# Seam between layer 0 and layer 1 of a four-layer graph network: late blocks transposed before the value rows, masks between the value copies, exponentials read from PSUM and bounded afterwards

### What is the reference?

```python
h = jnp.maximum(_layernorm(x), 0.0)
x = x + L0(h, adj)      # chunked softmax attention, 4 heads, output projection, +h, layernorm
h = jnp.maximum(_layernorm(x), 0.0)
x = x + L1(h, adj)      # below
...
def L1(h, adj, W, a):
    Wh = h @ W
    e = Wh @ a[:D] + swapaxes(Wh @ a[D:], 1, 2)
    e = where(e > 0, e, 0.2 * e)
    alpha = softmax(where(adj > 0, e, -inf), axis=-1)
    return elu(alpha @ Wh)
```

### Which lines change?

- End of layer 0: the reciprocal deviation of blocks 0 to 3 comes from ScalarE (Ln, Exp) in place of GpSimd's power; GpSimd keeps only the shift. VectorE scales part 14 before the residual of blocks 0 to 3. The chain for the largest adjacency value (amax) moves behind the late blocks on TensorE and VectorE. ScalarE puts the late blocks' deviations between the early norms.
- TensorE in layer 1: 4 dummy products before and 2 after the first transposes (before: 3 behind the value rows); the second piece is transposed ahead of the value rows of blocks 0 to 3, which are split in two pairs.
- ScalarE: masks 3 to 7 stand one each between the value copies; before, masks 1 to 5 stood ahead of layer 1's exponentials and 6 and 7 among the copies.
- Exponentials: ScalarE reads s from PSUM with the bias -0.8 max d, and VectorE takes the minimum with exp(80) behind it; before, VectorE shifted and clamped s first and ScalarE's exponential came last.

```diff
             early = slice(0, T // 2)
             pool.wait_ge(S["var_ready"], VAR_EARLY)
-            pool.tensor_scalar(shift1[:], mv[:, early, 0], -1.0, None, ALU.mult)
-            link(pool.tensor_scalar(rstd[:, early], mv[:, early, 1], LN_EPS, None, ALU.add))
-            link(pool.tensor_tensor(rstd[:, early], rstd[:, early], minus_half[:, early], ALU.pow))
+            link(pool.tensor_scalar(shift1[:], mv[:, early, 0], -1.0, None, ALU.mult))
+            pool.wait_ge(S["isd_ready"], ISD_EARLY)
             pool.tensor_tensor(shift1[:], shift1[:], rstd[:, early], ALU.mult).then_inc(S["isd_pool"], 1)
...
# TensorE, end of layer 0: the amax_b product moves behind the late output products
-                pe.wait_ge(S["amax_row"], 1)
-                mm(slot[1][:, 0:1], ones[0:1, :], amax[0:1, 1:2], start=True, stop=True).then_inc(S["amax_b"], 1)
...
                     last.then_inc(S["o0_psum"], 1)
+                pe.wait_ge(S["amax_row"], 1)
+                mm(slot[1][:, 0:1], ones[0:1, :], amax[0:1, 1:2], start=True, stop=True).then_inc(S["amax_b"], 1)
...
# TensorE, layer 1
+                keep_clock(acc[:, 1, 0:P], WARM1_BEFORE)      # 4
                 piece_transposed1(0)
+                keep_clock(acc[:, 1, 0:P], WARM1_AFTER)       # 2
                 pe.wait_ge(S["wa_ready"], 1)
                 d_term(0)
                 s_term(0)
+                piece_transposed1(1)
                 pe.wait_ge(S["o0_read"], 2)
-                values(PIECES1[0])
-                keep_clock(acc[:, 1, 0:P], WARM1_FIRST)       # 3
-                piece_transposed1(1)
+                values(PIECES1[0][0:2])
                 d_term(1)
                 pe.wait_ge(S["o0_read"], 3)
                 piece_transposed1(2)
                 s_term(1)
                 d_term(2)
                 s_term(2)
+                values(PIECES1[0][2:4])
                 pe.wait_ge(S["adjf"], 1)
                 values(PIECES1[1])
-                pe.wait_ge(S["dmax1_ready"], 1)
+                pe.wait_ge(S["nb1_ready"], 1)
                 values(PIECES1[2]).then_inc(S["v1_psum"], 1)
                 keep_clock(acc[:, 0, 0:P], WARM1)
...
# ScalarE, layer 1
-                act.wait_ge(S["s1_shifted"], 1)
-                go(tB[:, 0:HALF], tA[:, 0:HALF], ACT.Exp, scale=-(1 - ALPHA)).then_inc(S["r1_ready"], 1)
+                act.wait_ge(S["nb1_ready"], 1)
+                for i in range(NH):
+                    cs = slice(i * HALF, (i + 1) * HALF)
+                    act.wait_ge(S["s1_psum"], 2 * i + 1)
+                    go(tA[:, cs], slot[2][:, cs], ACT.Exp, scale=-(1 - ALPHA),
+                       bias=dmax1[:, 4:5]).then_inc(S["e1_raw"], 1)
                 act.wait_ge(S["dm1_ready"], 1)
                 go(c1, dm1, ACT.Exp, scale=1 - ALPHA)
                 go(d1, dm1, ACT.Exp, scale=ALPHA).then_inc(S["c1_ready"], 1)
-                act.wait_ge(S["s1_shifted"], 2)
-                go(tB[:, HALF:N], tA[:, HALF:N], ACT.Exp, scale=-(1 - ALPHA)).then_inc(S["r1_ready"], 1)
...
                     go(v1[:, c, 0:P], view[:, c, 0:P], ACT.Copy, scale=d1[:, c:c + 1]).then_inc(S["v1_ready"], 1)
-                    if c in (3, 7):
-                        edge_masks([6 + (3, 7).index(c)])
+                    if 2 <= c < T - 1:
+                        edge_masks([c + 1])
...
# ScalarE, order of calls behind layer 0
             edge_masks(range(0, 1))
-            early_norm1()
+            inverse_deviation(slice(0, T // 2), VAR_EARLY)
+            act.wait_ge(S["isd_pool"], 1)
+            early_norm1(0)
+            early_norm1(1)
             late_deviation(1, VAR_LATE)
+            early_norm1(2)
+            early_norm1(3).then_inc(S["early_ready"], 1)
             late_deviation(2, VAR_LATE + 1)
             piece_transposed1(0)
+            late_deviation(1, VAR_LATE + 2)
             edge_masks(range(1, 2))
-            late_deviation(1, VAR_LATE + 2)
-            edge_masks(range(2, 3))
             late_deviation(2, VAR_LATE + 3)
             piece_transposed1(1)
-            edge_masks(range(3, 4))
             piece_transposed1(2)
-            edge_masks(range(4, 6))
+            edge_masks(range(2, 3))
             layer1()
...
# VectorE, end of layer 0
+                scale(CHUNKS0 - 2)
                 scale_and_add(0)
-                scale(CHUNKS0 - 2)
-                norm_stats(0, xs)
+                block_stats(0, xs)
+                scale_last(1)
+                scale_last(2)
+                half_stats(0)
...
                 v.tensor_reduce(amax[0:1, 1:2], slot[1][0:1, 0:P], AX.X, ALU.max).then_inc(S["amax_row"], 1)
-                scale_last(1)
-                scale_last(2)
-                v.wait_ge(S["amax_b"], 1)
-                (three small operations on amax, now behind the first maximum)
...
# VectorE, layer 1: shift(i) becomes
-                    v.tensor_scalar(tA[:, cs], slot[2][:, cs], dmax1[:, 3:4], -100.0, ALU.add,
-                                    ALU.max).then_inc(S["s1_shifted"], 1)
+                    v.wait_ge(S["e1_raw"], i + 1)
+                    v.tensor_scalar(tB[:, cs], tA[:, cs], R_MOST, None, ALU.min).then_inc(S["r1_ready"], 1)
...
+                v.tensor_scalar(dmax1[:, 4:5], dmax1[:, 3:4], -(1 - ALPHA), None, ALU.mult).then_inc(S["nb1_ready"], 1)
```

More of the change, by code:

```diff
@@ L33 @@
 BIG = 1e38
+R_MOST = float(np.exp(80.0))
 FLOOR = -1e30
@@ L60 @@
 WARM1 = 9
-WARM1_FIRST = 3
+WARM1_BEFORE, WARM1_AFTER = 4, 2
 COPY_LAG, T_LAG, VALUES_LAG = 2, 1, 1
@@ L74 @@
 ROW_TILE = 32
+ISD_EARLY = 4
 VAR_RESIDUAL, VAR_EARLY, VAR_LATE, VAR_2, VAR_3 = 3, 4, 5, 9, 11
@@ L240, in build @@
         eps = sb("eps", [P, 2])
-        dmax1 = sb("dmax1", [P, len(PIECES1) + 1])
+        dmax1 = sb("dmax1", [P, len(PIECES1) + 2])
         shift1 = sb("shift1", [P, T // 2])
@@ L1020, in late_deviation, with early_norm1 @@
                 inverse_deviation(slice(PIECES1[k][0], PIECES1[k][-1] + 1), var)
[L1022 to L1028, removed]
+            def early_norm1(b):
+                return go(hx[:, block_at(b)], xs[:, block_at(b)], ACT.Identity, scale=rstd[:, b:b + 1],
+                          bias=shift1[:, b:b + 1])
             def keys0(i):
@@ L1584, in layer0 @@
                         v.tensor_reduce(amax[:, 0:1], largest[:], AX.X, ALU.max).then_inc(S["amax_t"], 1)
+                scale(CHUNKS0 - 2)
                 scale_and_add(0)
-                scale(CHUNKS0 - 2)
-                norm_stats(0, xs)
+                block_stats(0, xs)
+                scale_last(1)
+                scale_last(2)
+                half_stats(0)
+                isds["isd_ready"] += 1
                 isds["isd_pool"] += 1
@@ L1590, in layer0 @@
                 v.tensor_reduce(amax[0:1, 1:2], slot[1][0:1, 0:P], AX.X, ALU.max).then_inc(S["amax_row"], 1)
-                scale_last(1)
-                scale_last(2)
-                v.wait_ge(S["amax_b"], 1)
-                link(v.tensor_scalar(amax[:, 2:3], slot[1][:, 0:1], 0.0, PRIOR_EPS, ALU.max, ALU.add))
-                link(v.reciprocal(amax[:, 3:4], amax[:, 2:3]))
-                v.tensor_scalar(amax[:, 4:5], amax[:, 3:4], PRIOR_EPS, None, ALU.mult).then_inc(S["adjf"], 1)
                 v.wait_ge(S["o0_psum"], 2)
@@ L1610, in layer0, with factors_bounded @@
                 v.tensor_reduce(dmax1[:, 0:1], piece_at(0), AX.X, ALU.max)
+                v.wait_ge(S["amax_b"], 1)
+                link(v.tensor_scalar(amax[:, 2:3], slot[1][:, 0:1], 0.0, PRIOR_EPS, ALU.max, ALU.add))
+                link(v.reciprocal(amax[:, 3:4], amax[:, 2:3]))
+                v.tensor_scalar(amax[:, 4:5], amax[:, 3:4], PRIOR_EPS, None, ALU.mult).then_inc(S["adjf"], 1)
             def layer1():
-                def shift(i):
+                def factors_bounded(i):
                     cs = slice(i * HALF, (i + 1) * HALF)
-                    v.wait_ge(S["s1_psum"], 2 * i + 1)
-                    v.tensor_scalar(tA[:, cs], slot[2][:, cs], dmax1[:, 3:4], -100.0, ALU.add,
-                                    ALU.max).then_inc(S["s1_shifted"], 1)
+                    v.wait_ge(S["e1_raw"], i + 1)
+                    v.tensor_scalar(tB[:, cs], tA[:, cs], R_MOST, None, ALU.min).then_inc(S["r1_ready"], 1)
                 for k in (1, 2):
@@ L1626, in layer1 @@
                 link(last)
-                last = v.tensor_reduce(dmax1[:, 3:4], dmax1[:, 0:3], AX.X, ALU.max).then_inc(S["dmax1_ready"], 1)
-                v.wait_ge(S["dmax1_ready"], 1)
-                shift(0)
+                link(v.tensor_reduce(dmax1[:, 3:4], dmax1[:, 0:3], AX.X, ALU.max))
+                v.tensor_scalar(dmax1[:, 4:5], dmax1[:, 3:4], -(1 - ALPHA), None, ALU.mult).then_inc(S["nb1_ready"], 1)
+                factors_bounded(0)
                 v.wait_ge(S["v1_psum"], 1)
@@ L1632, in layer1 @@
                 v.tensor_scalar(dm1, view[:, :, P], dmax1[:, 3:4], None, ALU.subtract).then_inc(S["dm1_ready"], 1)
-                shift(1)
+                factors_bounded(1)
```

### Where does the old version spend its time?

The page is one execution under the profiler, slowest core; times in us unless marked ns, Lnnn a source line. Parts: engine busy times, 40 slices in busy tenths (PEclk is TensorE's granted clock), DMA queues, the critical chain, the costliest instruction groups (busy, mean ns, idle before and its releaser), DMA issues.

```text
span 278.1 us, 5290 instructions; the slowest of 8 cores (275.5 to 278.1 us)
## 1 busy us (share of the span) xinstructions
PE 249.8 (90%) x2009; PEld 136.6 (49%) x2009; DVE 235.7 (85%) x447; ACT 213.9 (77%) x320; POOL 142.5 (51%) x102
## 2 busy tenths in 40 slices
PE   3999999999969899899999999999994796889885
PEld 3442222332245789567677777777661221122223
DVE  3499999999985796879988899999759979989953
ACT  3489797968775998866999988888447999689911
POOL 5001332110044001099999999997201799769940
PEclk9999999999997999999999999999999569597999
DMA  4999000000000200014410000000000000000002
GB/s 119 247 344 285 18 4 0 2 0 0 4 0 0 75 2 2 2 62 111 144 62 2 0 2 2 0 4 4 2 0 0 0 2 0 0 2 0 1 0 78
DMA packets 3913, 11.02 MB, mean 40 GB/s; under 512 B 688, under 2 KB 944, under 8 KB 3888
## 3 DMA queue, kind: packets, MB, share of 16 engines
q1 hardware_dynamic: 3600, 10.16, 11.8%
q10 hardware_dynamic: 288, 0.53, 0.9%
HBM read 10.16 MB, written 0.52 MB: 38 GB/s over the span
## 4 chain that ended last, share of the span: by engine, by line
PE 67%; DVE 21%; ACT 5%; issue 4%; DMA 1%; POOL 0%; DVEq 0%; ACTq 0%
PE psum L523 11%; PE acc L960 9%; PE acc L806 7%; PE psum L784 6%; PE acc L662 6%; PE psum L636 4%; DVE ring L1821 4%; PE psum L769 3%; PE acc L769 3%; PE psum L646 2%; PE acc L953 2%; DVE ring L1474 2%; DVE tiles L1821 2%; DVE tC L1484 1%; PE psum L597 1%
## 5 line engine op out<-in xcount | busy, mean ns | idle before, releaser
L509 POOL TENSOR_TENSOR tiles<-tiles,edge 128x1024 f32<-128x1024 f32 x20 | 47.0, 2394 | 24.1 <-ACT tiles L1254 24.1
L458 POOL TENSOR_TENSOR xs<-xs,tC 128x512 f32<-128x512 f32 x9 | 11.6, 1290 | 61.9 <-DVE tC L1484 61.9
L1670 DVE CUSTOM_DVE_ANT_0 ring<-psum,maskB 128x1024 f32<-128x1024 f32 x32 | 38.9, 1217 | 0.0
L1068 ACT ACTIVATE ring<-psum 128x1024 f32<-128x1024 f32 x32 | 31.2, 1022 | 8.7 <-PE psum L646 7.4
L473 POOL TENSOR_SCALAR maskB<-v 128x1024 bf16<-128x1024 int32 x8 | 29.0, 3637 | 15.9 <-DVE hn L1347 8.1
L1165 ACT ACTIVATE ring<-ring,small 128x1024 f32<-128x1024 f32 x32 | 36.8, 1149 | 0.2 <-DVE small L1670 0.2
L960 PE MATMUL acc<-tiles,v 128*32 128x512 f32 x128 | 34.9, 690 | 1.2 <-POOL tiles L509 1.2
L523 PE MATMUL psum<-ident,ring 128*128 128x128 f32 x256 | 33.6, 273 | 0.0
L523 PEld LDWEIGHTS psum<-ident,ring 128*128 128x128 f32 x256 | 29.3, 140 | 5.6 <-issue 1.9
L1821 DVE SCALAR_TENSOR_TENSOR ring<-psum,vn,edge 128x1024 f32<-128x1024 f32 x24 | 29.1, 1276 | 2.8 <-issue 1.4
L960 PE MATMUL acc<-ring,v 128*32 128x512 f32 x96 | 28.0, 753 | 1.0 <-DVE hT L1821 1.0
(11 more groups left out here) (299 smaller groups left out, 653.2 us busy)
## 6 DMA issues: line engine op xcount, KB each, us to landing
edge<-in_adjT SPq DMA_DIRECT2D x8, 512.0 KB, 11.7
v<-in_adj SPq DMA_DIRECT2D x8, 512.0 KB, 4.1
xin<-in_x SPq DMA_DIRECT2D x2, 256.0 KB, 3.6
rows<-in_rows ACTq DMA_DIRECT2D x1, 512.0 KB, 8.4
out<-xs SPq DMA_DIRECT2D x2, 256.0 KB, 2.1
wT<-in_matrices SPq DMA_DIRECT2D x1, 320.0 KB, 13.8
wT<-in_matrices SPq DMA_DIRECT2D x1, 256.0 KB, 5.6
w<-in_L_gnn_W SPq DMA_DIRECT2D x2, 64.0 KB, 14.0
```

The costliest lines, as they stand in the source:

```text
L509: pool.tensor_tensor(tile, tile, edge[:, n % T, :], ALU.mult).then_inc(S["p3_pool"], 1)
L1068: go(ring[:, u % RING, :], slot[slot0(u)], ACT.Exp, scale=SCALE).then_inc(S["e0_done"], 1)
L1670: v.tensor_tensor_reduce(out=ring[:, w % RING, :], in0=slot[1 - w % 2], in1=maskB[:, w // H0, :], scale=-SCALE, scalar=-FLOOR, op0=ALU.add ...
```

### What were the times without the change?

| | before |
|---|---|
| median of 3 runs | 279.69 us (279.55 to 280.27) |
| profiled execution | 279.87 us |
| its span, slowest core (7) | 278.1 us |
| PE busy | 249.8 us (90%) |
| DVE busy | 235.7 us (85%) |
| ACT busy | 213.9 us (77%) |
| POOL busy | 142.5 us (51%) |
| granted TensorE clock, cores | 0.957 to 0.968 |

### Faster or slower?

The kernel needs nearly the same time, 0.44% less.

Timed beside the kernel before, the changed kernel took 0.9956 of its time (95% interval 0.9935 to 0.9977): medians of 279.91 us (20 runs) against 281.07 us (20 runs). By the ratio, the 279.69 us of the first three runs become 278.5 us, 1.2 us less. The execution that was profiled took 278.15 us (before 279.87), and its slowest core is core 2 with 276.4 us (before core 7 with 278.1). Ratios leave out the executions in which one die of the chip ran over 1% longer than the other at a lower granted clock, or that took over 1.5% more than the fastest of the same kernel.

The account below looks back on a forecast made before the run. It took a chain of hand-overs, not a full engine, as the bound, with ScalarE becoming the limit. Gains of 0.9 + 1.1 = 2.0 us, less about 0.2 for small operations, gave 279.7 - 1.8 = 277.9 us, between 276.4 and 279.7.

Parts of the forecast that it names:

- Faster, about 1.8 us: Whole kernel: 279.7 - 1.8 = 277.9 us; faster by over 0.3% with chance 0.70, within 0.3% with 0.20.
- The clock is worth about 1.7 us on the d and s products: TensorE, start of layer 1: first d and s products save about 1.7 us if the dummies hold the clock.
- The late variances start about 1 us earlier: VectorE, end of layer 0: late blocks' variances start about 1 us earlier, as amax, waited on for 0.90 us, leaves its path.
- The first weight tile about 3 us earlier, about 2 with the clock lost: Layer 1: first weight tile about 3 us before its 94.24 us, about 2 us even with the clock lost.
- The edge logarithms 0.9 us earlier: ScalarE, layer 1: edge logarithms start only about 0.9 us before 98.01, since masks 3 to 7 stand among the copies.
- ScalarE becomes the limit: Layer 1: ScalarE's 1.10 us wait for products goes; second exponential, at 113.37, comes 0.9 + 1.1 = 2.0 us earlier.
- the terms of the sum: Layer 1's second exponential: 0.9 us from earlier edge logarithms plus 1.1 us from ScalarE's vanished wait, 2.0 us together.
- The other side: TensorE loses the clock ahead of layer 2's projections: TensorE idles over 2 us, projections at half clock cost about 1.8 us; with later masks 280.7 us; slower had chance 0.10.

### Why was the prediction right in direction and wrong in its account?

The main cause of the measured outcome is TensorE's clock at the products that open layer 1, the d and s terms of blocks 0 to 3. In the kernel before, four of eight cores fell from 2.4 to 1.2 GHz (granted clock 0.58 to 0.60 in the window of 83.5 to 87.5 us, 1.00 on the others) while they ran them, behind two idle times of 1.25 and 0.78 us, and reached layer 2 1.6 us later than the others, counted from VectorE's last clip of layer 0, as are all starts below. The six dummy products of the change stand in both gaps: TensorE idles 1.09 us ahead of the transposes, where without them it would be 2.26, and 0.33 us behind them, and all cores stay at 1.00. With these dummies alone added to the kernel before, it took 0.9929 (0.9892 to 0.9965) of its time; the full change takes 0.9956 (0.9935 to 0.9977); the full change without them takes 1.005 (1.0013 to 1.0086), and all eight cores lose the clock. The rest of the change gains nothing: with it a core reaches layer 2's first row maximum at 50.6 us, and a core of the kernel before that kept its clock at 50.5.

The steps of the prediction that failed are two. It took the path of the slowest core, with the clock lost, for the path of the kernel: four of eight cores had kept the clock and gained nothing. And it had the edge logarithms come 0.9 us earlier, where they came 0.0 us earlier than on a core that had lost the clock and 1.7 us later than on one that had kept it.

The Trainium skill, TensorE: Matmul & The Clock Gate, Part 1, says that the gate follows how busy the PE has been recently and calls the number of slow products variable from run to run. The traces agree, even between the cores of one execution: the same instructions, with the same idle times of 1.25 and 0.78 us, took 1.09 us on one core and 1.79 us on another.

Step by step:

- **Faster, about 1.8 us.** Right in direction; it was 1.2 us by the ratio and 1.7 us in the profiled pair. The median of 279.91 us lies above the range's 279.7; the kernel before, timed beside it, was at 281.07 us and no longer at 279.69, since the three runs behind that number all fell into the faster of its two groups (ten of 20 executions at 279.5 to 280.3 us, eight at 281.9 to 282.3). By the ratio the forecast of 277.9 us is off by 0.6 us.
- **The clock is worth about 1.7 us on the d and s products.** The size was right (1.6 to 1.7 us at the first weight tile), but I read it off the slowest core and took it for a gain on all. Four cores had nothing to gain, so the mean span of the eight fell only from 276.8 to 275.8 us.
- **The late variances start about 1 us earlier.** Mis-sized: they start 0.5 us earlier (5.5 us, 6.0 before). The early scaling set GpSimd's addition going beside VectorE's residual of blocks 0 to 3, which then took 2.15 us, not 1.13; with these two steps of VectorE back in their old order it took 1.13 again and the variances still started at 5.5.
- **The first weight tile about 3 us earlier, about 2 with the clock lost.** On a core that had lost the clock it was 2.9 us earlier, on one that had kept it 1.2. With the dummies left out it was 0.2 to 1.4 us earlier, since the new order also makes the idle time ahead of the transposes longer (2.26 us) and the lower clock lasts longer.
- **The edge logarithms 0.9 us earlier.** This failed: 0.0 us against the cores that had lost the clock, and 1.7 us later than on those that had kept it. ScalarE's copies of the value rows start 2.9 us earlier (91.64 - 74.51 = 17.1 against 20.0), and the three more masks among them, 0.95 us each, take all of it: from the first copy to the first logarithm it is 6.75 us, not 3.9.
- **ScalarE becomes the limit.** Right. Its wait of 1.10 us went, and VectorE waits 1.70 us for it instead. With two of its passes left out, the second elu exponential came 1.3 us earlier on every core. With the change it stood 1.6 us earlier than before, not 2.0. Even that size is in part luck: with logarithms that hadn't moved, the terms of the sum give 1.1 us. The other 0.5 us come from ScalarE no longer waiting behind that either; the trace of before shows 0.24 us of it, ahead of layer 2's first Relu.
- **The other side: TensorE loses the clock ahead of layer 2's projections.** The mechanism exists and is new: TensorE idles 0.88 and 0.86 us around one short transpose (not over 2 us), and in the four profiles that have these idle times it struck 4 cores of 32, none in the kernel before and none with the dummies alone. It cost 0.6 to 1.3 us on such a core, not 1.8. With six more dummies in that gap it struck none, yet the ratio was 0.9963 (0.993 to 0.9997) beside 0.9956 (0.9925 to 0.9987); in both profiled executions the slowest core was one that had begun layer 0 2 to 3 us late.

That last point is also why the profiled pair shows 1.7 us and the times 1.2. The time is that of the slowest of eight cores, and a core may lose time in four places: 1.6 us at the d products (before only), 0.6 to 1.3 us at layer 2 (after only), 2 to 3 us at the start (both) and up to 2.5 us at the end (both). The last is the spread of what the cores took from layer 2's first row maximum to the end, 149.3 to 151.8 us over all the profiles. TensorE's clock falls there on every core (granted clock 0.76 to 0.86 from 210 to 260 us in the kernel before). One core of the kernel before lost its clock at the d products, had 0.86 in that stretch and ended at 276.0 us; the three others that had lost it had 0.80 and ended at 278.0 to 278.1. Whether the clock alone makes that spread wasn't tested.

A core that is late in one of the first three places only mostly ends at 277 to 278.6 us, before and after. This is why the faster half of the executions of the kernel before is hardly slower than the changed kernel. In 21 of the 54 executions of it that ran beside the experiments the time was 281.8 to 283 us, with one or more cores at 280.1 to 280.6. Cores that began late and then lost the clock would account for these: in the changed kernel without its dummies three such cores ended at 280.4 to 280.7 us. No profile of the kernel before caught one, so this is argued and not shown. With the change the clock is no longer lost at the d products; in its timed runs 15 of 19 executions have one to three cores at 277 to 279 us, none has one above, and the profiled one had none over 276.4. How much each place adds to the median wasn't measured by itself; that dummies alone gain more than the full change (0.9929 against 0.9956) isn't shown either, as the intervals overlap.

### What carries over to other kernels?

Read the cores apart, with the granted clock in a window, before you explain a stage from the slowest core: half of them may run the same instructions at twice the speed. Where TensorE stands between two short idle times ahead of wide products, try a few dummy products alone first; here two lines gave no less than the reordering of four engines that contained them. Work that is moved behind the critical step of an in-order engine is paid for there: three masks of 0.95 us took back the 2.9 us that the earlier copies had won. Time the kernel often enough to see whether its executions form groups: the median of three runs was that of the faster group alone.

### What did the runs show of the hardware that was not expected?

- The clock falls on some cores and not on others, with the same instructions and idle times; idle times of 1.25 and 0.78 us around one short series of transposes took 4 cores of 8, 2.26 and 0.78 us took 8 of 8, two of about 0.9 us took 4 of 32, and 1.09 and 0.33 us (with the dummies) none of 32.
- Four VectorE operations with two inputs in SBUF took 1.13 us alone and 2.15 us while GpSimd added 128 x 512 floats (1.32 us). One of the four stood until that addition was over (75.97 to 77.34 us, the addition 75.87 to 77.19), and the other three took 0.34 us each. The Trainium skill, SBUF — State Buffer, section SBUF: two separate sides, says that such operations and GpSimd's contend for one pair of ports, which whoever starts first holds for its whole instruction. The trace agrees: one operation waited out the addition, and 1.02 us were lost against an addition of 1.32 us.
- Layer 0's first projections took 5.48 us on one core and 3.68 us on another of the same execution, the first ones at half the pace (one every 0.86 us, later one every 0.43). In another run a core that used the second half of x at 5.17 us took 5.79 us and one that used it at 5.03 took 3.70, so a late load of x isn't the reason. What is wasn't tried.
